# Expert weights on SyncE's queue, down weights ahead on ScalarE's, and the edge columns of a half made by one product and one sum

## The edit

Three things are done. The two loads of the expert weights go from ScalarE's queue to SyncE's, behind `c_z` and ahead of the second batch's field, and the load of the down weights follows the small vectors directly on ScalarE's queue. ScalarE's setup is put in another order (`c_z` scaled first, the second half of the first batch between the rows of the table), and the table's stores go in plain order without waiting for two accumulating loads. Ym, D and Yp lie in one tile, and so do their edge coefficients, so that one product of 32 elements a partition and one sum make both edge columns of a half, where two of 16 and two sums did.

```diff
-        c_yghost = sb("c_yghost", [P, 2, T, 4])
-        c_dedge = sb("c_dedge", [P, 2, T, 4])
+        c_edges = sb("c_edges", [P, 2, 2, T, 4])
+        by_column = c_edges[:, :, :, :, :].rearrange("p h k t q -> p (h k) t q")
+        c_yghost, c_dedge = by_column[:, 0:4:3, :, :], by_column[:, 1:3, :, :]
...
+        YmDYp = sb("YmDYp", [P, 3, 2, T, H])
+        Ym, D, Yp = (YmDYp[:, n, :, :, :] for n in range(3))
...
+            for k in range(2):                       # SyncE, behind c_z
+                some = slice(k * (E // 2), k * (E // 2) + E // 2)
+                sp.dma_start(expert[:, some, :], expert_W[some].rearrange("e p a -> p e a")).then_inc(expert_in[k], 16)
             sp.dma_start(f[:, 1, :, :], x_v[1]).then_inc(f_in[1], 16)
...
-            sp.wait_ge(s["cym_in"], 16)
-            sp.wait_ge(s["cc_in"], 16)
-            for n in (1, 0, *range(2, G)):
+            for n in range(G):
                 comb_store(n)
...
-            act.dma_start(expert[:, 0:E // 2, :], ...).then_inc(expert_in[0], 16)
             act.dma_start(downN, down_W).then_inc(s["down_in"], 16)
-            act.dma_start(expert[:, E // 2:E, :], ...).then_inc(expert_in[1], 16)
...
-            act.wait_ge(s["bias_ready"], CB)
-            comb_rows(0)
             act.wait_ge(grid_in["B2"], 16)
             for J in (slice(0, H + 1), slice(H + 1, DD)):
                 act.activation(c_z[:, :, J], c_z[:, :, J], ACT.Copy, scale=0.5).then_inc(s["z_ready"], 1)
+            act.wait_ge(s["bias_ready"], CB)
+            comb_rows(0)
             comb_rows(1)
-            comb_rows(2)
             act.wait_ge(s["seeded"], 5)
             centre_weights(0, 0, 0)
+            comb_rows(2)
+            scale_half(0, 0, 1)
+            centre_weights(0, 0, 1)
             comb_rows(3)
             comb_rows(4)
-            scale_half(0, 0, 1)
-            centre_weights(0, 0, 1)
             comb_rows(5)
...
+            def edge_products(h, ends):
+                dve.tensor_tensor(out=edge_part[:, h, :, :, :], in0=ends.unsqueeze(1).broadcast_to([P, 2, T, 4]), in1=c_edges[:, h, :, :, :],
+                                  op=ALU.mult).then_inc(s["de_ready"], 1)
+            def edge_columns(h):
+                col = slice(0, 1) if h == 0 else slice(H - 1, H)
+                dve.tensor_reduce(YmDYp[:, h:h + 2, h, :, col], edge_part[:, h, :, :, :], AX.X, ALU.add).then_inc(s["edge_done"], 1)
...
-                dve.tensor_tensor(out=de_part[:, h, :, :], in0=ends, in1=c_dedge[:, h, :, :], op=ALU.mult).then_inc(s["de_ready"], 1)
-                dve.tensor_tensor(out=yg_part[:, h, :, :], in0=ends, in1=c_yghost[:, h, :, :], op=ALU.mult).then_inc(s["yg_ready"], 1)
+                edge_products(h, ends)
                 dve.tensor_tensor(out=U[:, h, :, :], ...)
                 dve.wait_ge(s["de_ready"], n + 1)
-                dve.tensor_reduce(edge, de_part[:, h, :, :], AX.X, ALU.add).then_inc(s["edge_done"], 1)
+                edge_columns(h)
...
                 dve.tensor_tensor(out=Ym[:, h, :, 1:H], ...)
-                dve.wait_ge(s["yg_ready"], n + 1)
-                dve.tensor_reduce(ghost, yg_part[:, h, :, :], AX.X, ALU.add).then_inc(s["ghost_done"], 1)
```

More of the change, by code:

```diff
@@ L80, in stencil_adapter_kernel @@
         one = sb("one", [P, 1])
-        U, V, Yp, Ym, C = (sb(n, [P, 2, T, H]) for n in ("U", "V", "Yp", "Ym", "C"))
+        U, V, C = (sb(n, [P, 2, T, H]) for n in ("U", "V", "C"))
+        YmDYp = sb("YmDYp", [P, 3, 2, T, H])
+        Ym, D, Yp = (YmDYp[:, n, :, :, :] for n in range(3))
         Z = sb("Z", [P, T, DD])
-        D = sb("D", [P, 2, T, H])
         W = sb("W", [P, T, H])
-        yg_part = sb("yg_part", [P, 2, T, 4])
-        de_part = sb("de_part", [P, 2, T, 4])
+        edge_part = sb("edge_part", [P, 2, 2, T, 4])
         xT = sb("xT", [P, CB, S])
@@ L133, in stencil_adapter_kernel @@
                  "comb_ps_ready comb_sb_ready border_step ghosts_ready idx_step rows_ready "
-                 "picks_ready u_ready u_ps_ready z_done zcol_done d_done ym_done xp_done pads_zeroed de_ready yg_ready ycol_done edge_done ghost_done xm_done uv_done y_done "
+                 "picks_ready u_ready u_ps_ready z_done zcol_done d_done ym_done xp_done pads_zeroed de_ready ycol_done edge_done xm_done uv_done y_done "
                  "x_ready x_taken xb_ready h_ready hid_ready y_ready mean_done squares_done g_done ve_done rstd_ready out_ready")
@@ L301, in first_products @@
                 pool.wait_ge(s["z_ready"], 2)
-                pool.tensor_tensor(out=c_dedge[:, :, :, :], in0=ends_of(c_z[:, :, :]), in1=w_edge[:, 2, :, :, :], op=ALU.mult).then_inc(s["edge_ready"], 1)
+                pool.tensor_tensor(out=c_dedge, in0=ends_of(c_z[:, :, :]), in1=w_edge[:, 2, :, :, :], op=ALU.mult).then_inc(s["edge_ready"], 1)
                 pool.wait_ge(s["z_done"], 1)
@@ L391, in _ @@
             act.dma_start(vec_b[V_DOWNB:V_DOWNB + 1, :], down_b.rearrange("(a p) -> a p", a=1)).then_inc(s["vecs_in"], 16)
-            act.dma_start(expert[:, 0:E // 2, :], expert_W[0:E // 2].rearrange("e p a -> p e a")).then_inc(expert_in[0], 16)
             act.dma_start(downN, down_W).then_inc(s["down_in"], 16)
-            act.dma_start(expert[:, E // 2:E, :], expert_W[E // 2:E].rearrange("e p a -> p e a")).then_inc(expert_in[1], 16)
             act.wait_ge(s["weights_t"], 1)
@@ L424, in scale_half @@
                     if h:
-                        act.wait_ge(s["yg_ready"], 1)
+                        act.wait_ge(s["de_ready"], 1)
                         act.wait_ge(s["ym_done"], 1)
@@ L607, in first_stencil @@
                 pe.wait_ge(s["ym_done"], 1)
-                pe.wait_ge(s["ghost_done"], 1)
+                pe.wait_ge(s["edge_done"], 1)
                 for c in range(2):
@@ L791, in column_grid @@
                 dve.wait_ge(s["pads_zeroed"], 8)
-                dve.tensor_tensor(out=yg_part[:, :, :, :], in0=ends_of(B1s), in1=w_edge[:, 0, :, :, :], op=ALU.mult).then_inc(s["yghost_ready"], 1)
-                dve.tensor_tensor(out=c_yghost[:, :, :, :], in0=ends_of(c_ym[:, :, :]), in1=w_edge[:, 1, :, :, :], op=ALU.mult).then_inc(s["yghost_ready"], 1)
+                dve.tensor_tensor(out=edge_part[:, 0, :, :, :], in0=ends_of(B1s), in1=w_edge[:, 0, :, :, :], op=ALU.mult).then_inc(s["yghost_ready"], 1)
+                dve.tensor_tensor(out=c_yghost, in0=ends_of(c_ym[:, :, :]), in1=w_edge[:, 1, :, :, :], op=ALU.mult).then_inc(s["yghost_ready"], 1)
                 dve.wait_ge(s["yghost_ready"], 2)
-                dve.tensor_tensor(out=c_yghost[:, :, :, :], in0=c_yghost[:, :, :, :], in1=yg_part[:, :, :, :], op=ALU.add).then_inc(s["yghost_ready"], 1)
+                dve.tensor_tensor(out=c_yghost, in0=c_yghost, in1=edge_part[:, 0, :, :, :], op=ALU.add).then_inc(s["yghost_ready"], 1)
             plus_grid()
@@ L816, in first_terms @@
                 dve.wait_ge(s["edge_ready"], 1)
-                dve.tensor_tensor(out=de_part[:, 0, :, :], in0=u_ps[:, :, 0:4], in1=c_dedge[:, 0, :, :], op=ALU.mult).then_inc(s["de_ready"], 1)
+                dve.wait_ge(s["yghost_ready"], 3)
+                edge_products(0, u_ps[:, :, 0:4])
                 expert_rows()
                 dve.wait_ge(s["de_ready"], 1)
-                dve.tensor_reduce(D[:, 0, :, 0:1], de_part[:, 0, :, :], AX.X, ALU.add).then_inc(s["edge_done"], 1)
+                edge_columns(0)
                 dve.wait_ge(s["d_done"], 1)
@@ L825, in first_terms @@
                 dve.wait_ge(s["cym_in"], 16)
-                dve.wait_ge(s["yghost_ready"], 3)
-                dve.tensor_tensor(out=yg_part[:, 0, :, :], in0=u_ps[:, :, 0:4], in1=c_yghost[:, 0, :, :], op=ALU.mult).then_inc(s["yg_ready"], 1)
                 dve.tensor_tensor(out=Ym[:, 0, :, 1:H], in0=u_ps[:, :, 0:H - 1], in1=c_ym[:, :, 0:H - 1], op=ALU.mult).then_inc(s["ym_done"], 1)
-                dve.wait_ge(s["yg_ready"], 1)
-                dve.tensor_reduce(Ym[:, 0, :, 0:1], yg_part[:, 0, :, :], AX.X, ALU.add).then_inc(s["ghost_done"], 1)
             def expert_rows():
@@ L858, in row_terms @@
                 if known(n, 2):
-                    dve.wait_ge(s["ghost_done"], n - 1)
-                dve.tensor_tensor(out=de_part[:, h, :, :], in0=ends, in1=c_dedge[:, h, :, :], op=ALU.mult).then_inc(s["de_ready"], 1)
-                dve.tensor_tensor(out=yg_part[:, h, :, :], in0=ends, in1=c_yghost[:, h, :, :], op=ALU.mult).then_inc(s["yg_ready"], 1)
-                ghost, edge = (Ym[:, h, :, 0:1], D[:, h, :, 0:1]) if h == 0 else (Yp[:, h, :, H - 1:H], D[:, h, :, H - 1:H])
+                    dve.wait_ge(s["edge_done"], n - 1)
+                edge_products(h, ends)
                 dve.tensor_tensor(out=U[:, h, :, :], in0=u_ps[:, :, :], in1=c_xp[:, :, J], op=ALU.mult).then_inc(s["xp_done"], 1)
                 dve.wait_ge(s["de_ready"], n + 1)
-                dve.tensor_reduce(edge, de_part[:, h, :, :], AX.X, ALU.add).then_inc(s["edge_done"], 1)
+                edge_columns(h)
                 q = pair_of(b, k, h, 5)
```

## The program it belongs to

```
Af = A_grid[None] * f[:, None]
Bf = B_grid[None] * f[:, None]
gradv_Af  = _grad(Af[:,0], 1) + _grad(Af[:,1], 2)
gradvv_Bf = _grad2(Bf[:,0], 1) + _grad2(Bf[:,1], 2) + _grad(_grad(Bf[:,2], 2), 1) + _grad(_grad(Bf[:,2], 1), 2)
x = maximum(f + (-gradv_Af + gradvv_Bf * 0.5) * dt, 0)
hidden = gelu(x @ down_W.T + down_b)                                   # 512 -> 128
hidden = hidden @ expert_W[id].T + expert_b[id] + domain_emb[id]       # one of 16 experts per batch
out = layernorm(hidden @ up_W.T + up_b + x) * gamma + beta             # 128 -> 512
```

## Baseline

| what | before |
|---|---|
| median of 3 runs | 661.8 us |
| profiled execution, its own time | 662.12 us |
| span of its profile | 660.3 us |
| TensorE busy (matmul) | 612.8 us, 93% |
| VectorE busy | 592.9 us, 90% |
| ScalarE busy | 542.4 us, 82% |
| GpSimd busy | 558.4 us, 85% |
| mean granted TensorE clock | 0.992 |
| chain that ended last, by engine | POOL 60%, issue 19%, PE 10%, DMA 6% |

### One profiled run, no edit

How to read it: one execution, slowest core, us unless ns; L and a number is a source line. 1 busy time by engine, 2 the same in 40 slices (tenths; PEclk the granted TensorE clock), 3 DMA queues, 4 the chain that set the end, 5 groups by cost and what they waited for, 6 DMA issues and landing times.

```text
span 660.3 us, 12903 instructions
## 1 busy us (share of the span) xinstructions
PE 612.8 (93%) x3907; PEld 464.9 (70%) x3907; DVE 592.9 (90%) x903; ACT 542.4 (82%) x991; POOL 558.4 (85%) x493
## 2 busy tenths in 40 slices
PE   2169599999999999999999999999999999999994
PEld 1125577777777778777777777778777777777782
DVE  7236679999999999999999999999999999999975
ACT  0218499999999999999999999999999999999964
POOL 3104979999999999999999999999999999999961
PEclk9999799999999999999999999999999999999999
DMA  8936936776666666677766666666777766666452
GB/s 277 337 98 225 254 98 176 208 189 174 192 188 178 179 175 191 191 207 207 207 170 182 190 189 175 171 190 187 199 207 207 192 168 192 187 181 179 104 183 95
DMA packets 34191, 123.75 MB, mean 187 GB/s; under 512 B 3695, under 2 KB 5798, under 8 KB 29182
## 3 DMA queue, kind: packets, MB, share of 16 engines
q1 hardware_dynamic: 22128, 86.75, 34.9%
q0 software_dynamic: 9552, 35.15, 30.5%
q10 hardware_dynamic: 2494, 1.64, 0.9%
HBM read 52.19 MB, written 38.31 MB: 137 GB/s over the span
## 4 chain that ended last, share of the span: by engine, by line
POOL 60%; issue 19%; PE 10%; DMA 6%; ACT 1%; POOLq 1%; ACTq 1%; DVE 1%; DVEq 0%
POOL Yp L359 20%; POOL C L352 11%; POOL D L335 8%; POOL D L333 8%; DMA U<-in_L_cond_down_W_dram 5%; POOL U L342 5%; PE x_ps L638 3%; POOL var_eps L364 3%; POOL rstd L366 2%; PE y_ps L581 2%; PE x_ps L682 2%; DMA U<-D 1%; PE y_ps L672 1%; POOL Ym L349 1%; POOL Z L328 1%
## 5 line engine op out<-in xcount | busy, mean ns | idle before, releaser
L352 POOL TENSOR_TENSOR C<-f,W 128x1024 f32<-128x1024 f32 x63 | 159.3, 2528 | 4.9 <-ACT W L444 0.8
L359 POOL TENSOR_TENSOR Yp<-u,c_yp 128x1020 f32<-128x1020 f32 (+1 forms) x63 | 149.8, 2378 | 0.0
L672 PE MATMUL y_ps<-comb,hT 128*128 128x512 f32 x256 | 131.0, 593 | 0.8 <-ACT hT L533 0.8
L682 PE MATMUL x_ps<-xT,downT 128*128 128x512 f32 x256 | 115.2, 593 | 0.7 <-ACT xT L511 0.7
L674 PEld LDWEIGHTS y_ps<-wide,xbT 128*128 128x128 f32 x512 | 64.0, 140 | 67.5 <-issue 67.5
L434 ACT ACTIVATE u_ps<-f,dt_u 128x1024 f32<-128x1024 f32 x64 | 71.4, 1115 | 40.5 <-DVE V L878 40.4
L902 DVE SCALAR_TENSOR_TENSOR y_ps<-y_ps,neg_mean,gamma 128x512 f32<-128x512 f32 x128 | 90.2, 751 | 4.6 <-ACT spent L494 4.6
L856 DVE TENSOR_TENSOR Z<-u_ps,c_z 128x1024 f32<-128x1024 f32 x63 | 77.2, 1225 | 18.7 <-ACT u_ps L434 16.2
L918 DVE SCALAR_TENSOR_TENSOR g<-y_ps,rstd,beta 128x512 f32<-128x512 f32 x128 | 89.6, 742 | 1.6 <-POOL rstd L366 1.3
L494 ACT ACTIVATE spent<-y_ps,neg_mean 128x512 f32<-128x512 f32 x128 | 86.9, 692 | 0.0
L878 DVE TENSOR_TENSOR V<-u_ps,D 128x1024 f32<-128x1024 f32 x63 | 77.2, 1225 | 8.4
(11 more groups left out here) (143 smaller groups left out, 1216.5 us busy)
## 6 DMA issues: line engine op xcount, KB each, us to landing
f<-in_x_dram SPq DMA_DIRECT2D x32, 1024.0 KB, 4.9
out_dram<-g SPq DMA_DIRECT2D x64, 512.0 KB, 2.9
U<-D POOLq DMA_DIRECT2D x63, 512.0 KB, 5.0
comb<-comb_dram SPq DMA_DIRECT2D x32, 258.0 KB, 4.3
comb_dram<-g SPq DMA_DIRECT2D x2, 774.0 KB, 6.9
comb_dram<-staged SPq DMA_DIRECT2D x1, 1032.0 KB, 6.0
c_c<-in_L_cond_B_grid_dram SPq DMA_DIRECT2D x1, 1024.0 KB, 4.8
c_xm<-in_L_cond_A_grid_dram SPq DMA_DIRECT2D x1, 1024.0 KB, 9.4
```

What stands on the lines that cost most here:

```text
L352: pool.tensor_tensor(out=C[:, h, :, :], in0=f[:, k, :, J], in1=W[:, :, :], op=ALU.mult).then_inc(s["c_done"], 1)
L359: pool.tensor_tensor(out=Yp[:, h, :, 0:n], in0=u[:, k, :, lo:lo + n], in1=c_yp[:, :, lo:lo + n], op=ALU.mult).then_inc(s["y_done"], 1)
L672: pe.matmul(y_ps[t][:, :], hT[:, t * P:t * P + P], comb[:, k, 0:DD], start=True, stop=False, skip_group_check=True)
L682: last = pe.matmul(x_ps[(CB + k) % 2][:, :], downT[:, c, :], xT[:, c, :], start=(c == 0), stop=(c == CB - 1))
```

## Expected

The prediction took the down weights' load to bound the setup and GpSimd, running without a pause, to bound mid-run. Gains of 11 us (experts earlier) + 4 us (addition of D onto U), about 15 us, gave 647 us, range 640 to 654.

## On the chip

The kernel now needs 1.7% less time.

| what | before | after |
|---|---|---|
| median | 661.89 us (4 runs, 661.31 to 662.11) | 650.22 us (4 runs, 649.53 to 652.58) |
| ratio | 1 | 0.9831, 95% interval 0.9805 to 0.9858 |
| span of the profile | 660.3 us | 648.0 us |
| TensorE busy | 612.8 us | 612.2 us |
| VectorE busy | 592.9 us | 587.3 us |

The kernel became 11.7 us faster, at busy times that are nearly the same: the work is not shorter, it starts earlier.

A forecast was written before the change was run, and what follows sets the result against it.

The forecast's parts named there:

- The down weights are the gate of the setup: Setup: the chain stands on the down weights' load, which should land near 20 us, about 19 us earlier than 38.8.
- The experts become the next gate and end near 50 us, a gain of about 11 us: Setup: experts behind c_z may land at 32 to 38 us, their matmuls ending near 50 us, not 61.4; about 11 us.
- A further 4 us from the addition of D onto U: Setup: the first addition of D onto U, which held TensorE, can run under the experts; 4 to 8 us, 4 counted.
- the first term: Setup: the 16 experts' matmuls end near 50 us and not at 61.4, a gain of about 11 us.
- the table's stores as the next gate: Setup: the table's stores and its first load become the gate that limits the further gain of 4 to 8 us.
- The edge columns bring 0 to 2 us, as they lie off the path: Mid-run: about 0.28 us x 63, 18 us of VectorE, go off the chain, as GpSimd runs without a pause; 0 to 2 us.

## Review

### Why the prediction was right, and where it was not

The prediction was 647 us, range 640 to 654; the kernel took 650.22 us against 661.89 before. **The main cause is the earlier start of the 16 expert matmuls: TensorE began them at 33.32 us instead of 45.23, 11.9 us earlier, and the span became 12.3 us shorter.** With the expert loads alone moved to SyncE's queue, and every other part of the kernel as before, the time was 650.8 us; with the edge columns alone made by one product and one sum it was 661.6 us, a ratio of 1.0004 (0.9993 to 1.0016).

**The down weights are the gate of the setup: right.** It was argued that they arrive at 38.8 us because half of the experts stand ahead of them on their queue, and would land near 20 us once those are gone. They were issued at 6.76 us and landed after 12.9 us, and TensorE transposed them at 19.90 us instead of 38.88. The packets that left that queue were about 500 bytes each; whether their size or only their place cost the time was not tested. The Trainium skill says (DMA: Bandwidth & Descriptors, in the section on queues, rings and completion order) that a DMA engine goes round between the queues packet by packet; the trace agrees as far as it goes, since the down weights landed at 19.7 us, ahead of `c_z`, which was issued earlier on SyncE's queue (at 6.16 us) and landed at 29.9 us.

**The experts become the next gate and end near 50 us, a gain of about 11 us: right.** They began the moment they landed, after a wait of 7.0 us, and the first stencil began at 49.13 us instead of 61.26, 12.1 us earlier. The down weights ahead are not enough: with the experts behind them on ScalarE's queue, the experts began at 39.5 us and the kernel took 657.5 us, 3.5 us less than the kernel before on that chip, where the whole change gains 11.7.

**A further 4 us from the addition of D onto U, which would run under the experts: this is the step that failed.** Its first half happened. That addition, which ran from 68.47 to 75.93 us before and held TensorE, was issued at 50.49 us, just behind the experts, and TensorE did not wait for it. Gone were a wait of 3.63 us for VectorE, the one of 2.35 us for the addition and a stretch in which groups of four matmuls took 1.06 us and not 0.60, and the down projection of batch 0 began 20.9 us earlier, 8.8 us more than the first stencil. Two steps later a loss of the same kind and nearly the same size stood in another place. The same addition for the next half, in batch 1, now ran beside the 1 MB load of batch 2's field and took 8.25 us; TensorE waited 5.58 us for it, and came out of the wait with the clock at 0.54 on average, where four matmuls again took 1.06 us. The stretch from the end of this wait to the up projection took 6.2 us, and 3.3 us before, so by the trace some 5.6 us of the loss are the wait and some 2.9 us the clock; no run parted the two. By the up projection of batch 0 the lead was 12.3 us, and it stayed there to the end: what comes behind takes 570.3 us in both kernels. The term measured 0.2 to 0.4 us instead of 4. The sum came out within the range because the first term, 11 us, measured 11.9 and carried it; alone it gives 650.8 us.

The prediction named the table's stores as the next gate and overlooked that whatever starts earlier also meets other transfers. With that 1 MB load held back until the addition had landed, the addition took 4.57 us and the wait was 1.85 us, and from the first stencil to the end the kernel needed 3.4 us less than the changed one, although the held load then met the addition of the following half, which took 9.32 us. So most of the 4 us was lost in this collision, as far as one execution shows. The time of that kernel, 653.1 us, does not show it: in the profiled execution the experts landed later and the first stencil began 5.0 us later, ahead of anything that the held load can touch.

**The edge columns bring 0 to 2 us, as they lie off the path: right, but by a wrong count and a wrong ground.** The count was that 18 us of VectorE would go (0.28 us x 63). VectorE's busy time fell by 5.6 us only. Short instructions overlap: before, the three products below start 0.08 us apart though each of the two short ones lasts 0.17 us (timeline of the kernel before), so one of them cost the engine about 0.08 us here and not its length.

```profile
391.12 0.17 DVE L861 TENSOR_TENSOR de_part<-u_ps,c_dedge 128x16 f32<-128x16 f32 x1
...
391.20 0.17 DVE L862 TENSOR_TENSOR yg_part<-u_ps,c_yghost 128x16 f32<-128x16 f32 x1
...
391.28 1.22 DVE L864 TENSOR_TENSOR U<-u_ps,c_xp 128x1024 f32<-128x1024 f32 x1
```

The ground was that GpSimd runs without a pause in mid-run while VectorE is nearly as full, so that the path goes by GpSimd. VectorE was in fact the fuller of the two (429.9 of 440 us, against 419.4). With one instruction of about 0.5 us less in each half, GpSimd waited 0.65 to 0.69 us in each of the batches looked at and a batch took the same 18.07 us. What has no gap is TensorE: its matmuls fill 440 of 440 us in mid-run by the profile, which models their ends, with a granted clock of 1.00, before and after. That TensorE sets the pace fits all runs, but no run made its work shorter.

**The range.** The experts' landing varies from one execution to the next: in the profiles of the kernels that have them on SyncE's queue they began between 33.3 and 37.0 us, and with the queues and orders changed and the edge columns as before the times went from 648.7 to 654.3 us. Why it varies was not found out. It is also why the share of ScalarE's new order stays open: from the first stencil to the up projection of batch 0 it took 29.6 us without that order and 27.5 to 29.4 us with it, in the kernels that leave the field's load as it is.

### What to carry to other kernels

Look in the setup for the one small load that everything on an in-order engine waits for, and see what stands ahead of it on its queue: here 512 KB in packets of about 500 bytes ahead of 256 KB went with 18.8 us. Price a gain at the first place where an engine that is full from there on takes over, and before adding a second term ask which other transfer the thing that starts earlier will meet. Where the start varies from one execution to the next, price an edit from the first step behind that start, and not by the whole time alone. When every engine seems full, a chain of waits along one of them does not show that this one sets the pace: take a little work from it and see whether it begins to wait.

### What was not expected of the hardware

The accumulating DMA of 512 KB from SBUF to SBUF, whose median was 5.1 us over the whole run, took 8.25 us beside 1 MB on another queue, 4.57 us with that load held back, and 9.32 us where the held load met the next one. TensorE's clock fell behind 7 us in which it was busy for 1.97 us, and it was back at 1.00 in the stretch from 78 us on.
